# Experts' results scattered to their tokens' places by names, instead of gathered at the end

## What was changed

The result of a tile is scattered, as soon as it is evacuated, to the place of its token in `home_y` (k * 2048 + token). GpSimd issues one scatter for each block of 128 rows. The names of the rows, 4 bytes each, are scattered in the attention stage one iteration behind the rows, to the same places (`home_of_row`, filled before with names behind the tokens' places), and SyncE loads them for each tile. At the end SyncE waits for the stores of all tiles that hold rows and loads `home_y` with eight plain DMAs; GpSimd gathers nothing. `slots` and `odd_slots` are gone. The tables of the single tiles move from the end of the attention stage to the experts stage (`single_tiles` before the first tile, `single_scales` in it), and the first two loads of rows and the second load of weights move there too.

```diff
-        self.ys_d = nc.dram_tensor("sorted_y", (BLOCKS * P, D), F32, kind="Internal").ap()
+        self.home_d = nc.dram_tensor("home_y", (TOP * B * S + E * ROOM + TILE, D), F32, kind="Internal").ap()
+        self.name_d = nc.dram_tensor("home_of_row", (E * ROOM + TILE, 1), I32, kind="Internal").ap()
...
+            if i == 1:
+                sp.dma_start(R.name_d.rearrange("(p n) o -> p (n o)", p=P), unnamed[:]).then_inc(names_cleared, 16)
...
-        def load_first(j):
-            expert = sp.value_load(R.owner[0:1, j:j + 1], min_val=0, max_val=E - 1)
-            sp.dma_start(R.raw1[:, j].rearrange("p (k n) -> p k n", k=KT),
-                         w_1[bass.ds(expert, 1)].rearrange("o (k p) n -> p (o k) n", p=P))\
-              .then_inc(R.w1_in[j], 16)
-
-        load_first(0)
-        sp.wait_ge(source_ready, 1)
-        sp.wait_ge(scattered, 16 * TOP * TT * B)
-        for j in range(2):
-            row = sp.value_load(R.source[0:1, j:j + 1], min_val=0, max_val=E * ROOM)
-            sp.dma_start(R.xin[:, j], R.xs_d[bass.ds(row, TILE)].rearrange("(t p) d -> p t d", p=P))\
-              .then_inc(R.x_in[j], 16)
-            if j == 0:
-                load_first(1)
-        sp.wait_ge(mask_written, 16 * 3)
+        expert = sp.value_load(R.owner[0:1, 0:1], min_val=0, max_val=E - 1)
+        sp.dma_start(R.raw1[:, 0].rearrange("p (k n) -> p k n", k=KT),
+                     w_1[bass.ds(expert, 1)].rearrange("o (k p) n -> p (o k) n", p=P)).then_inc(R.w1_in[0], 16)
+        sp.wait_ge(mask_written, 16 * 2)
...
+        setup.link(pool.iota(R.homes[:], pattern=[[B * S, TOP], [P, NT]], base=0, channel_multiplier=1))
+        setup.link(pool.iota(unnamed[:], pattern=[[1, (E * ROOM + TILE) // P]], base=TOP * B * S,
+                             channel_multiplier=(E * ROOM + TILE) // P))
...
+            if has(i, -3):
+                if i == 3:
+                    pool.wait_ge(names_cleared, 16)
+                for k in range(TOP):
+                    for t in range(TT):
+                        pool.indirect_dma_start(R.name_d, bass.IndirectOffsetOnAxis(ap=slot[:, k, t:t + 1], axis=0),
+                                                R.homes[:, k, (i - 3) * TT + t:(i - 3) * TT + t + 1], None)\
+                            .then_inc(R.named, 16)
...
+                wait(dve, R.named, 16 * TOP * TT * b)
                 dve.tensor_copy(slot[:], slot_f[:]).then_inc(slot_ready, 1)
...
+        def load_home(j, u):
+            wait(sp, home_in[u], 16 * (j // 2))
+            row = sp.value_load(source[0:1, bass.ds(column(j), 1)], min_val=0, max_val=E * ROOM + (XT - blocks(j)) * P)
+            with nc.allow_non_contiguous_dma(reason="1 KB"):
+                sp.dma_start(home[:, j, 0:blocks(j)],
+                             R.name_d[bass.ds(row, blocks(j) * P)].rearrange("(t p) o -> p (t o)", p=P))\
+                  .then_inc(home_in[u], 16)
+
+        sp.wait_ge(R.scattered, 16 * TOP * TT * B)
+        load_x(0, 0)
+        load_w1(1)
+        load_x(1, 1)
         load_w2(0)
 
         def step(j, u, i):
+            if j == 0:
+                sp.wait_ge(lone_ready, 1)
             if j + 2 < NTILE:
                 load_w1(j + 2)
             if j + 1 < NTILE:
                 load_w2(j + 1)
             if j + 2 < NTILE:
                 load_x(j + 2, u)
+            if j == 0:
+                sp.wait_ge(R.named, 16 * TOP * TT * B)
+            load_home(j, u)
...
+        sp.wait_ge(stores_ready, 1)
+        for u in range(2):
+            count = sp.value_load(stores[0:1, u:u + 1], min_val=16 * SPREAD, max_val=16 * stored_blocks(NTILE - 2 + u))
+            sp.wait_ge(y_stored[u], count)
+            sp.sem_inc(R.home_ticks)
+        for s in range(NT // GROUP):
+            for k in range(TOP):
+                rows = R.home_d[k * B * S + s * GROUP * P:k * B * S + (s + 1) * GROUP * P]
+                sp.dma_start(yg[:, s * GROUP:(s + 1) * GROUP, k], rows.rearrange("(t p) d -> p t d", p=P))\
+                  .then_inc(gathered[s], 16)
...
-        pool.wait_ge(slot_ready, 1)
-
-        for u in range(2):
-            count = pool.value_load(stores[0:1, u:u + 1], min_val=16 * 6,
-                                    max_val=16 * ((NTILE + 1) // 2))
-            pool.wait_ge(y_stored[u], count)
-            pool.sem_inc(R.pool_tick)
-        for t in range(NT):
-            for k in range(TOP):
-                pool.indirect_dma_start(yg[:, t, k], None, ys_d,
-                                        bass.IndirectOffsetOnAxis(ap=slot[:, k, t:t + 1], axis=0))\
-                    .then_inc(gathered[t // GROUP], 16)
+        for k in range(TOP):
+            for t in range(TT):
+                pool.indirect_dma_start(R.name_d, bass.IndirectOffsetOnAxis(ap=R.slot[:, k, t:t + 1], axis=0),
+                                        R.homes[:, k, (B - 1) * TT + t:(B - 1) * TT + t + 1], None)\
+                    .then_inc(R.named, 16)
+
+        def step(j, u, i):
+            pool.wait_ge(y_evac, j + 1)
+            pool.wait_ge(home_in[u], 16 * (j // 2 + 1))
+            for t in range(blocks(j)):
+                pool.indirect_dma_start(R.home_d, bass.IndirectOffsetOnAxis(ap=home[:, j, t:t + 1], axis=0),
+                                        yt[:, u, t], None).then_inc(y_stored[u], 16)
+
+        schedule(step)
...
-        def store(j, u, i):
-            wait(act, y_evac, j + 1)
-            act.dma_start(tile_rows(ys_d, j), yt[:, u, 0:blocks(j)]).then_inc(y_stored[u], 16)
...
+                act.wait_ge(lone_scaled, 1)
             if j + 2 < NTILE:
                 high_w1(j + 2)
...
-        def slots():
-            all_rows = (P, NT, E)
-            c.link(dve.scalar_tensor_tensor(at[:], over(first[:].unsqueeze(1), all_rows), float(TILE), R.place[:],
-                                            ALU.mult, ALU.add))
-            c.link(dve.tensor_scalar(base[:, 0], R.tiles[:], float(TILE), None, ALU.mult))
-            c.link(dve.scalar_tensor_tensor(base[:, 1], R.odd_rank[:], float(P), base[:, 0], ALU.mult, ALU.subtract))
-            c.link(dve.tensor_scalar(base[:, 1], base[:, 1], float(PAIRS * TILE), None, ALU.add))
-            c.link(dve.tensor_scalar(ends[:], R.odds[:], float(P), None, ALU.mult))
-            c.link(dve.tensor_scalar(move[:], at[:], float(PAIRS * TILE), None, ALU.is_ge))
-            c.link(dve.scalar_tensor_tensor(at[:], move[:], ends[:, 0:1], at[:], ALU.mult, ALU.add))
...
-        def odd_slots():
-            all_rows = (P, NT, E)
-            c.link(dve.tensor_tensor(is_odd[:], R.place[:], over(base[:, 0].unsqueeze(1), all_rows), ALU.is_ge))
...
-            c.link(dve.tensor_reduce(slot_f[:], pw[:], X, ALU.add))
+        alone = slice(ALL_PAIRS, COLUMNS)
+
+        def single_tiles():
+
+            c.link(dve.scalar_tensor_tensor(more[:], over(R.rows[:].unsqueeze(1), (P, E, B * S // TILE)), -float(P),
+                                                over(R.run[:].unsqueeze(2), (P, E, B * S // TILE)), ALU.add, ALU.is_lt))
...
+            dve.tensor_scalar(R.source[:, alone], single_f[:, 1], float(E * ROOM), None, ALU.add).then_inc(lone_ready, 1)
+
+        def single_scales():
+
+            c.link(dve.tensor_tensor(match[:, :, 0:E], over(single_f[:, 0].unsqueeze(2), (P, SINGLES, E)),
...
+            dve.drain().then_inc(lone_scaled, 1)
...
-            wait(dve, y_stored[u], 16 * i)
+            if j >= 2:
+                dve.wait_ge(y_stored[u], 16 * stored_blocks(j - 2))
             dve.tensor_copy(yt[:, u, 0:blocks(j)], py[:, u].rearrange("p (t d) -> p t d", t=XT)[:, 0:blocks(j)]).then_inc(y_evac, 1)
...
+        single_tiles()
         evac_x(0, 0)
...
+                single_scales()
             low_hidden(j, u)
...
-            if 2 <= j < 7:
-                (slots, odd_slots, used_tiles, gates, factors)[j - 2]()
+            if 2 <= j < 5:
+                (used_tiles, gates, factors)[j - 2]()
...
-            dve.wait_ge(gathered[s], 16 * TOP * GROUP)
+            dve.wait_ge(gathered[s], 16 * TOP)
```

More of the change, by code:

```diff
@@ L120, in sb @@
             return ctx.enter_context(nc.sbuf_tensor(n, shape, dt))
-        self.pool_tick = ctx.enter_context(nc.semaphore("pool_tick"))
+        self.homes = sb("homes", [P, TOP, NT], I32)
+        self.slot = sb("slot", [P, TOP, TT], I32)
         self.x2 = sb("x2", [P, NT, D], F32)
@@ L126, in __init__ @@
         self.wk = sb("wk", [P, TOP, NT], F32)
-        self.place = sb("place", [P, NT, E], F32)
         self.run = sb("run", [P, E], F32)
@@ L145, in __init__ @@
         self.x_in = [sem("x_in0"), sem("x_in1")]
+        self.scattered = sem("scattered")
+        self.named = sem("named")
+        self.slot_ready = sem("slot_ready")
+        self.home_ticks = sem("home_ticks")
+        self.source_f = sb("source_f", [P, ALL_PAIRS], F32)
         self.below = sb("below", [P, E, E], F32)
@@ L306, in attention @@
     skipped = sb("skipped", [P, ALL_PAIRS, E], F32)
[L307 to L312, removed]
     owner_f = R.owner_f
```

(121 more changed lines are left out.)

## What the kernel has to compute

```python
def _L0_ffn_ref(h, Wr, W1, W2):            # h: (8, 256, 256); E = 8 experts, F = 1024
    g = softmax(h @ Wr)
    top2_w, top2_idx = top_k(g, 2)
    top2_w = top2_w / sum(top2_w, axis=-1, keepdims=True)
    hid = relu(einsum('bsh,ehf->bsef', h, W1))
    expert_out = einsum('bsef,efh->bseh', hid, W2)
    top2_out = take_along_axis(expert_out, top2_idx[..., None], axis=2)
    return sum(top2_out * top2_w[..., None], axis=2)

x = layernorm(x + self_attention(x))
x = layernorm(x + cross_attention(x, ctx, mask))
x = layernorm(x + _L0_ffn_ref(x, Wr, W1, W2))
```

## Where the time went without the edit

| | us |
|---|---|
| median of three runs | 865.07 |
| lowest, highest | 861.67, 869.39 |
| the profiled execution, its time | 867.78 |
| its span in the trace | 866.0 |
| busy in it: PE, DVE, ACT, POOL | 675.4, 597.8, 363.3, 154.6 |

### Profiler output for the unedited kernel

How to read it: one execution, slowest core, us unless ns; L and a number is a source line. 1 busy time by engine, 2 the same in 40 slices (tenths; PEclk the granted TensorE clock), 3 DMA queues, 4 the chain that set the end, 5 groups by cost and what they waited for, 6 DMA issues and landing times. The chain is left out here.

```text
span 866.0 us, 16548 instructions
## 1 busy us (share of the span) xinstructions
PE 675.4 (78%) x6344; PEld 531.8 (61%) x6344; DVE 597.8 (69%) x1275; ACT 363.3 (42%) x624; POOL 154.6 (18%) x180
## 2 busy tenths in 40 slices
PE   4259678888988988889888777667999999999500
PEld 3236556665765765667656544266888999999500
DVE  3554576676776866867767537266999999988354
ACT  1014144345344434443454431405656666665213
POOL 2312022222240241132210401110000000000472
PEclk9578899999999999999999986877999999999855
DMA  4655965766749656657662430527978897786243
GB/s 134 85 121 129 141 79 99 131 117 90 125 97 149 78 115 116 80 127 128 117 82 62 120 47 2 171 79 270 337 233 267 277 326 258 279 273 206 86 127 110
DMA packets 100519, 127.14 MB, mean 147 GB/s; under 512 B 7608, under 2 KB 90072, under 8 KB 100440
## 3 DMA queue, kind: packets, MB, share of 16 engines
q1 hardware_dynamic: 80632, 95.01, 49.4%
q10 hardware_dynamic: 16736, 22.68, 8.7%
q0 software_dynamic: 3072, 8.39, 3.0%
HBM read 84.49 MB, written 16.00 MB: 116 GB/s over the span
## 5 line engine op out<-in xcount | busy, mean ns | idle before, releaser
L959 ACT ACTIVATE p<-ps 128x384 f32<-128x384 f32 (+1 forms) x256 | 131.9, 543 | 96.9 <-PE ps L715 48.1
L1114 DVE TENSOR_REDUCE cross_mx<-pm 128x2 f32<-128x512 f32 x128 | 84.3, 686 | 58.6 <-PE pm L684 58.6
L1623 PE MATMUL ph<-xTt,w 128*128 128x256 f16 (+1 forms) x1152 | 109.5, 256 | 0.0
L1635 PE MATMUL py<-w,hid 128*128 128x256 f16 x936 | 105.9, 273 | 0.0
L1623 PEld LDWEIGHTS ph<-xTt,w 128*128 128x128 f16 x1152 | 96.8, 99 | 9.7
L1635 PEld LDWEIGHTS py<-w,hid 128*128 128x128 f16 x936 | 91.2, 98 | 10.4
L1117 DVE TENSOR_REDUCE self_mx<-pm 128x3 f32<-128x384 f32 x128 | 68.4, 554 | 33.5 <-PE pm L689 32.2
L1677 ACT ACTIVATE hid<-ph 128x512 f16<-128x512 f32 (+1 forms) x96 | 49.3, 517 | 72.6 <-PE ph L1623 72.5
L688 PE MATMUL pm<-self_ks,self_qs 96*128 96x128 bf16 (+1 forms) x256 | 50.8, 255 | 28.8 <-DMA self_ks<-self_kp 17.3
L1593 POOL DMA_INDIRECT yg<-sorted_y,slot x32 | 30.7, 960 | 233.2 <-DMA sorted_y<-yt 223.8
L684 PE MATMUL pm<-cross_ks,cross_qs 99*128 99x256 bf16 x256 | 50.5, 286 | 14.7 <-DMA cross_qs<-cross_qp 8.6
(11 more groups left out here) (304 smaller groups left out, 1185.3 us busy)
## 6 DMA issues: line engine op xcount, KB each, us to landing
raw<-w SPq DMA_DIRECT2D x48, 1024.0 KB, 6.2
raw<-w ACTq DMA_DIRECT2D x16, 1024.0 KB, 7.1
self_qs<-self_qp SPq DMA_DIRECT2D x48, 128.0 KB, 4.8
cross_ks<-cross_kp SPq DMA_DIRECT2D x48, 128.0 KB, 4.5
cross_qs<-cross_qp SPq DMA_DIRECT2D x48, 128.0 KB, 4.6
self_ks<-self_kp SPq DMA_DIRECT2D x42, 128.0 KB, 7.7
xin<-sorted_x SPq DMA_DIRECT2D x15, 256.0 KB, 6.2
sorted_y<-yt ACTq DMA_DIRECT2D x15, 256.0 KB, 5.2
```

The source lines that it names most:

```text
L959: act.activation(p[:, h % (2 * FOUR), 0:n], ps[:, h % 2, 0:n], ACT.Exp).then_inc(exp_done, 1)
L1114: last = dve.tensor_reduce(T.mx[:, :, h], bank.rearrange("p (t k) -> p t k", t=TT), X, ALU.max)
L1623: last = pe.matmul(o, w1[:, u, a, k, f * P:(f + 1) * P], xT[:, u, b, k, 0:n_rows], start=(n == k == 0), stop=(n == len(PRODUCTS) - 1 and k ...
L1635: last = pe.matmul(py[:, u, t * D:(t + 1) * D], hid[:, u, a, f, t * P:(t + 1) * P], w2[:, j % 3, b, f], start=(f == n == 0), stop=(f == FT ...
```

## Timing with the edit

The edit saved 1.5% of the run time.

The changed kernel takes 853.27 us (median of 20 runs, 849.47 to 865.21), the kernel before 864.89 us (20 runs). The ratio is 0.9849, with a 95% interval from 0.9823 to 0.9874: about 13 us, or 1.5%, faster (the medians are 11.6 us apart). The profiled execution took 853.34 us, with a span of 851.6 us, 14.4 us less than the 866.0 of before.

What follows compares the result with a forecast made beforehand. The experts stage was taken as bound by VectorE first and TensorE later up to about 805 us, then a tail of about 55 us. 17 us less there and net about 3 before it, 20 off 865, gave 845 us, between 835 and 855.

Steps and rivals of the forecast that it cites:

- 3 us less on the way to it: Before the tail: slot tables save 4.2 us on VectorE, some 1.5 us come back for single-tile tables; net about 3.
- The tail: End of the experts stage: eight plain loads replace 32 gathers, VectorE sets the pace, end at 848.7, or 17 us less.
- The terms of the scatter as written: Last used tile, evacuated at 807.7: scatter about 1 us to issue, 2.7 to land, ending near 810.5.
- The tables of the slots: Stage before the experts: they leave VectorE where it is on the chain, 4.2 us less.
- The tables of the single tiles: About 5 us, moved behind the stage boundary; the wait for rows hides most, some 1.5 us come back.
- The names: Attention stage: 28 name scatters of 1.25 us each fall in idle stretches of GpSimd of 16 to 28 us.
- The strongest way to slower: Beside the tiles: name loads starve weight loads, 24 tiles wait 1.5 us longer each, 881 us; slower by over 1%: 0.04.

## Afterwards

### Why the prediction was right, and where it was off

It said faster, 845 us, with a range of 835 to 855 us. Measured were 853.27 us: the sign and the range hold, and the gain is two thirds of the forecast, 13 us instead of 20. **The main cause of the gain is the tail**: eight plain loads in place of 32 gathers shorten the time from the copy of the last used tile's result (tile 21) to the end from 58.7 to 39.6 us. With this tail alone put into the kernel before, it took 845.72 us instead of 865.22 (its rows then come in the order of the tiles, so its results are mixed up). **What takes some 30% of it back are four scatters of names**, which the last batch leaves to the start of the experts stage (the late names). With them left out (the last batch's results then go to spare rows) the kernel took 846.61 us, and in the trace the result of the last used tile came 5.6 us earlier.

The forecast had two terms, 17 us less in the tail and 3 us less on the way to it. The way became 5.6 us longer. That the time still lies in the range, under 2 us below its upper end, is in part luck: the tail gave 2 us more than forecast, and with the 17 us of the forecast the time would have been about 855 us.

- *The tail, forecast at 17 us less.* It was 19.1 less. The model behind it was right: the gathers were issued by GpSimd one by one, every 1.25 us, and VectorE waited 3.8 to 4.8 us for each group behind the first; the loads come faster than the 5.4 to 6.0 us that VectorE needs for one (its groups start at 820.63, 825.99, 832.00 and 838.01 us, with no wait between them), and from the last group to the end it took 13.6 us in both kernels. The forecast had 9.2 us from the start of the copy of tile 21 to the first group; it was 8.6. The other 1.2 us are the groups: 17.4 us for three instead of 18.6. The terms of the scatter as written (copied at 807.7, 1 us to issue, 2.7 to land) add up to 811.4 us and not to 810.5; the measured 3.2 us from the start of the copy to the first load is nevertheless what 810.5 stands for, since the 3.0 us to landing of such a scatter are counted from the start of its issue.
- *The tables of the slots, forecast at 4.2 us less on VectorE.* With the late names out of the way, the stretch from the first result to that of tile 21 took 187.3 us, against 191.0 before: 3.6 us less. That fits the term; the tables were not taken out alone.
- *The tables of the single tiles: "some 1.5 us come back".* Undersized. The forecast held that a wait for rows would hide most of them. They run on VectorE between the first weights and the first rows, and the rows were there: with the loads of rows back before the boundary and no late names, the rows of tile 0 were transposed from 585.64 us on, and VectorE took them up at 592.42, right behind the tables. The first result came 3.7 us later than in the kernel before. The saving of the slots' tables and the cost of these cancel each other. That is by elimination and by the order of VectorE's instructions (with the late names scattered before the boundary the chain of waits runs through these tables for 4.2 us); the tables alone were not moved back.
- *The names: the step that failed.* The prediction counted "the 28 name scatters inside attention" and found room for them, which is so; it left the last four out, at a price of nothing. They are issued from 585.2 to 590.7 us, beside the first loads of the experts stage, and the four loads of weights issued from 585 to 594 us take 13.3 us to land in the median instead of 5.4. PE waits 19.3 us for rows between 583 and 625 us, and 8.0 us without these scatters. Without them the last used tile's result comes 5.6 us earlier, with four more of them 4.1 us later. SyncE's wait for them, which keeps a weight load back until 603.5 us, has a part in it: moved one step later it gave 2.1 us in the trace, and nothing that the times show. Issued before the boundary they delay the stage by 7.3 us and the last used tile's result comes when it did (240.8 us after the last batch's first row scatter, against 241.0); the kernel took 851.65 us, no difference that four runs can show. Why 512 writes of 4 bytes slow the loads so much is not shown. What the traces show is that the size of the rows matters: these scatters, of 128 rows of 4 bytes, took 8.8 us to land in the median, and those of 128 rows of 1 KB took 3.0 us in the tail and 6.2 us beside the loads of weights, which landed in about 6 us all the same. The Trainium skill ("DMA: Bandwidth & Descriptors", Specifications) says that a transfer below 512 bytes makes the DMA engine read, modify and write. No run here shows whether that is the reason.
- *The strongest way to slower, names that starve the weights.* It did happen, but once, at the start, and by the writes. The loads of names beside the tiles (24 loads, 5.5 to 5.9 us to landing in the median) cost little that shows: in the kernel without the late scatters, which has these loads, the stretch from the first result to that of tile 21 is 3.6 us shorter, for 4.2 us of tables taken out, so some 0.6 us may be theirs. Landing times of weights beside the tiles (630 to 800 us) stayed at about 6 us (5.6 in the median after, 6.2 before).

Together, -19.1 (tail), -3.6 (tables of the slots), +3.7 (tables of the single tiles) and +5.6 us (late names) make -13.4 us, for the 13 us measured.

TensorE's clock is part of the 5.6 us. PE stood for 5.2 us before the rows of tile 2 came at 607.93, and the granted clock of the stretch from 608 to 612 us was 0.50, the level of 1.2 GHz; in the kernel before it was 1.00 from 596 to 614 us. The 48 matmuls of tile 1's hidden layer took 7.70 us there, and 5.40 both in the kernel before and in the one without the late names. The Trainium skill says the same in "TensorE: Matmul & The Clock Gate", Part 1: an engine that stood idle falls back to 1.2 GHz.

### What to carry to other kernels

Where one engine issues many small indirect transfers in a row at the end, and each needs more than a microsecond of it, do the indirect part earlier, tile by tile, beside engines that are busy anyway, and end with a few plain loads: here the plain loads were worth 19 us of 865, of which four late scatters took 5.6 back. Then follow every instance of the new work, the last one above all: what hides behind the compute of the next batch has no next batch at the last, and lands on the boundary between the stages. And a table that is moved to where an engine seems to wait costs time of its own, if what the engine waits for is already there: here 3.7 us instead of the 1.5 that were forecast.

### What was not expected of the hardware

- Four indirect scatters of 128 names of 4 bytes each, 2 KB in all, brought the rate of all DMA engines to 27 to 190 GB/s for 10 us (592 to 602 us of the changed kernel, at busy shares from 0.34 to 1.67), where it was 258 to 379 GB/s in the kernel before and 258 to 416 without these four. Doubling them raised the landing of a 128 KB load from 13.3 to 17.8 us.
- The same scatters ahead of the stage (issued from 572.8 to 577.6 us; from 576 us on the DMA engines moved at most 9 GB/s) took 6.6 us to land in the median, where scatters of 128 rows of 1 KB took 3.0 us in the tail of the changed kernel.
- Scatters of 28 x 128 such names in the attention stage had no visible price: the row scatters of the last batch begin at 571.00 us with them and at 571.85 without (567.7 to 574.9 in further kernels with them, 570.3 in one without).
